# Direct copies of the first heads, a fifth slot, and a new order of work ahead of the first attention score

## The diff under test

Rows of heads 0 and 1 that the first maxima need are copied from the part tiles straight into the stacks: queries by the SyncE queue, keys by GpSimd's. Pair 0 then loads only the other rows from DRAM. A fifth slot for parts lies where the weights of the first MLP product go later. In layers 0 and 1 the third parts of chunks 2 to 4 are formed by GpSimd, in the last layer all by VectorE. Loads go by pairs of heads, in a fixed order. The first pass's high maxima rows are issued by ScalarE's queue, its low rows by GpSimd's. TensorE computes two value tiles (four in the last layer) before the maxima and the others between them, and waits for the mask rows only at the first score. The last pass of a layer uses five PSUM banks for scores. The mask rows are stored ahead of the second half of the first layer's modulation.

```diff
-SLOTS = 4
+SLOTS = 5
+IN_PROB, IN_H, IN_RAW, IN_W1 = (0, 1), 2, 3, 4
...
+def score_bank(l, u):
+    first = units_before(l, TT * (len(PASSES[l]) - 1))
+    if u < first + 3:
+        return u % 3
+    return (first % 3, (first + 1) % 3, (first + 2) % 3, 4, 6)[(u - first) % 5]
...
-    spare = 4 if l == LAST else 2
+    spare = 0 if l == LAST else 2
...
-            n = 1 if p == 0 and kc in FIRST_SINGLE else full
+            if l == LAST:
+                n = 2 if p == 0 and kc < 4 else 1
+            else:
+                n = 1 if p == 0 and kc in FIRST_SINGLE else full
...
-    return (3, 0, 1, 2, 3)[e]
+    return (3, 0, 1, 2, 0)[e]
...
-            spread_mods(0, 1)
 
             sp.wait_ge(pool0, POOL0)
...
             sp.wait_ge(rows_stored, 32)
+            store_mods(0, 1)
...
+                def load_pair(i):
+                    for which in (0, 1):
+                        stack = k_stack if which else queries
...
+                            if i == 0:
+                                left = 1 - small
+                                dst, rows = dst[:, left:left + 1], rows[:, left:left + 1]
+                            sp.dma_start(dst, rows).then_inc(stack_loaded[i], 16)
+                def direct_queries(e, part):
+                    which, r0, heads, _ = first_block(l, 0)
+                    for head in range(2):
+                        row, first = r0 - CHUNKS[l][e] * P + head, LOW * head
+                        src = parts[e % SLOTS][row:row + (HD - 1) * heads + 1:heads, part:part + 1, 0:n]
+                        if part == 0:
+                            sp.dma_start(queries[first:first + 2 * HD, head, 0:n], src.broadcast_to([HD, 2, n])).then_inc(q_direct_loaded, 16)
+                        else:
+                            sp.dma_start(queries[first + 2 * HD:first + TERMS, head, 0:n], src[:, 0]).then_inc(q_direct_loaded, 16)
...
+                for e in (0, 1):
+                    store_high(e)
+                    store_low(e)
+                if l == LAST:
+                    wait_stored((0, 1))
+                    load_pair(1)
+                    load_pair(0)
+                    for e in (2, 3):
+                        store_high(e)
+                        store_low(e)
+                    wait_stored((2, 3))
+                    load_pair(2)
+                    load_pair(3)
+                    store_high(4)
+                    store_low(4)
+                    wait_stored([4])
+                    load_pair(4)
+                    load_pair(5)
+                else:
+                    wait_stored([0])
+                    load_pair(0)
+                    for e in (2, 3, 4):
+                        store_high(e)
+                        store_low(e)
+                    wait_stored([1])
+                    sp.wait_ge(neg_rows_loaded, 16 * (before("neg", l) + 2))
+                    load_pair(1)
+                    load_pair(2)
+                    if l == 0:
+                        load_mods(0, 1)
+                    wait_stored((2, 3, 4))
+                for p in range(1, len(PASSES[l])):
+                    load_neg(p)
+                    if l == LAST and p == 1:
+                        load_pair(6)
+                        load_pair(7)
+                    elif l < LAST and p + 2 < NH // 2:
+                        load_pair(p + 2)
...
+            def third_parts(l):
+                for e in range(2, NM):
...
+                    nc.gpsimd.tensor_tensor(parts[e % SLOTS][0:rows, 2, 0:cols], rest[e % 2][0:rows, 0:cols], parts[e % SLOTS][0:rows, 1, 0:cols],
+                                            ALU.subtract).then_inc(parts_done, 1)
...
+                if l != CROSS:
+                    first_keys(l)
+                    if l < LAST:
+                        third_parts(l)
+                    pool.wait_ge(rows_loaded, 32 * (l + 1 - (l > CROSS)))
+                    pool.wait_ge(aux_free, before("aux", l) + AUX[l].index(("split", 0)) + 1)
+                    for row, src in maxima_rows(l, 0, 1):
+                        pool.dma_start(row, src).then_inc(neg_low_loaded, 16)
...
-                    if e >= SLOTS:
-
-                        act.wait_ge(stored[e % SLOTS], stores(l, e % SLOTS, e - SLOTS + 1))
...
+                    act.wait_ge(neg_high_done, before("pass", l) + 1)
+                    for row, src in maxima_rows(l, 0, 0):
+                        act.dma_start(row, src).then_inc(neg_rows_loaded, 16)
...
-                else:
-                    queries_and_keys()
-                    pe.wait_ge(rows_loaded, 32 * (l + 1 - (l > CROSS)))
...
+                            if p == 0 and i == 0:
+                                pe.wait_ge(q_direct_loaded, 16 * before("q_direct", l + 1))
+                                pe.wait_ge(k_direct_loaded, 16 * before("k_direct", l + 1))
+                            if l == LAST and p == 0 and i == MAX_UNITS[l][0] // 2:
+                                pe.wait_ge(stack_loaded[1], pair_loads(l))
+                            if s > 0 and i % (2 * (t1 - t0)) == 0:
+                                pe.wait_ge(stack_loaded[h0 // 2], pair_loads(l))
...
+                            if p == 0:
+                                pe.wait_ge(neg_low_loaded, 16 * before("neg_low", l + 1))
+                                pe.wait_ge(rows_loaded, 32 * (l + 1 - (l > CROSS)))
+                                pe.wait_ge(stack_loaded[0], pair_loads(l))
...
-                    ahead = 4 if l < LAST else TT
+                    queries_and_keys()
+                    ahead = 4 if l == LAST else 2
                     for t in range(ahead):
-                        if t == 3:
-
-                            keep_awake(3, 9)
                         value_tile(t)
                     for i, item in enumerate(first):
                         auxiliary(item)
-                        if i + ahead < TT:
-                            value_tile(i + ahead)
+                        if ahead <= i + ahead - 1 < TT and i > 0:
+                            value_tile(i + ahead - 1)
                     pe.wait_ge(v_done, before("values", l + 1))
-                    keep_awake(2, 10)
+                    keep_awake(2, 5)
```

More of the change, by code:

```diff
@@ L117, in neg_row_loads, with hardware_neg_loads @@
     return 2 if t1 - t0 == TILES[l] else 2 * STAGE_HEADS[l]
+def hardware_neg_loads(l, p):
+    return neg_row_loads(l, p) // (2 if p == 0 else 1)
 GROUPS = [[(0, 2), (2, 4), (6, 4), (10, 4), (14, 2)]] * LAST + [[(h, 4) for h in range(0, NH, 4)]]
@@ L151, in c_last, with first_block @@
     return (what * NH + h1 - 1) // C_HEADS
+FIRST_CHUNK = [(0, 0)] * LAST + [(1, 0)]
+def first_block(l, which):
+    return [b for b in ROW_BLOCKS[l] if b[0] == which and b[3] == 0][0]
 def chunk_pieces(l, m):
@@ L172, in stores, with pair_loads @@
     return 32 * (n + sum(len(chunk_pieces(l, m)) for e, m in enumerate(CHUNKS[l][:chunks]) if e % SLOTS == slot))
[L175 to L185, removed]
+def score_bank(l, u):
[3 more added lines that the diff above has]
+    return (first % 3, (first + 1) % 3, (first + 2) % 3, 4, 6)[(u - first) % 5]
+def pair_loads(l):
+    return 64 * (l + 1 - (l > CROSS))
 FIRST_SINGLE = (0, 1, 3, 4)
@@ L234 @@
     "pass": [len(p) for p in PASSES],
-    "neg": [sum(neg_row_loads(l, p) for p in range(len(PASSES[l]))) for l in range(L)],
+    "neg": [sum(hardware_neg_loads(l, p) for p in range(len(PASSES[l]))) for l in range(L)],
+    "neg_low": [0 if l == CROSS else neg_row_loads(l, 0) // 2 for l in range(L)],
+    "q_direct": [0 if l == CROSS else 4 for l in range(L)],
+    "k_direct": [0 if l == CROSS else 6 for l in range(L)],
     "output": [0 if l == CROSS else STAGES[l] for l in range(L)],
@@ L374, in build_program @@
     stage.append(place("stage6", [P, T], F32, raw_region))
-    parts += [place(f"parts{i + 2}", [P, 3, T], BF16, where) for i, where in enumerate((h_region, raw_region))]
+    parts += [place(f"parts{i + 2}", [P, 3, T], BF16, where) for i, where in enumerate((h_region, raw_region, w1_region))]
     V = place("V", [P, TT, VCOLS], F32)
@@ L437, in build_program @@
         stored = [sem(f"stored{i}") for i in range(SLOTS)]
-        stack_loaded = [sem(f"stack_loaded{g}") for g in range(max(len(g) for g in GROUPS))]
+        q_direct_loaded = sem("q_direct_loaded")
+        k_direct_loaded = sem("k_direct_loaded")
+        neg_low_loaded = sem("neg_low_loaded")
+        neg_high_done = sem("neg_high_done")
+        wq_high = sem("wq_high")
+        stack_loaded = [sem(f"stack_loaded{g}") for g in range(NH // 2)]
         v_ready = sem("v_ready")
@@ L505, in q_of, with maxima_rows @@
             return (q_last if l == LAST else q_stack)[rows, head, cols]
+        def maxima_rows(l, p, j):
+            s, _, t0, t1 = PASSES[l][p]
+            n, heads = t1 - t0, STAGE_HEADS[l]
+            queries, at_once = (q_last if l == LAST else q_stack), heads if n == TILES[l] else 1
```

(154 more changed lines are left out.)

41 lines of the change are left out of this document (22 added, 19 removed).

## The program it belongs to

```python
ada = silu(c) @ W_ada + b_ada
shift1, scale1, gate1, shift2, scale2, gate2 = split(ada, 6)
h = layernorm(x) * (1 + scale1) + shift1
q, k, v = split_heads(h @ W_qkv + b_qkv)          # 16 heads of 18
attn = softmax(q @ k.T * 18 ** -0.5)
x = x + gate1 * ((attn @ v) @ W_proj + b_proj)
h = layernorm(x) * (1 + scale2) + shift2
x = x + gate2 * (gelu(h @ W_fc1 + b_fc1) @ W_fc2 + b_fc2)
```

## Baseline

| what | before |
|---|---|
| median of 3 runs (lowest to highest) | 1072.8 us (1067.19 to 1131.19) |
| the profiled execution: time, span of its slowest core | 1068.15 us, 1066.4 us |
| TensorE busy | 916.7 us (86%) |
| VectorE busy | 664.6 us (62%) |
| ScalarE busy | 515.1 us (48%) |
| GpSimd busy | 208.5 us (20%) |
| chain that ended last: TensorE, VectorE, DMA, SyncE queue | 60%, 17%, 12%, 4% |

### One profiled run, no edit

How to read it: one execution, slowest core, us unless ns; L and a number is a source line. 1 busy time by engine, 2 the same in 40 slices (tenths; PEclk the granted TensorE clock), 3 DMA queues, 4 the chain that set the end, 5 groups by cost and what they waited for, 6 DMA issues and landing times.

```text
span 1066.4 us, 15375 instructions; the slowest of 8 cores (1050.4 to 1066.4 us)
## 1 busy us (share of the span) xinstructions
PE 916.7 (86%) x6162; PEld 516.9 (48%) x6162; DVE 664.6 (62%) x1090; ACT 515.1 (48%) x906; POOL 208.5 (20%) x211
## 2 busy tenths in 40 slices
PE   1867999999889997899999988998379889975877
PEld 1552222222368875222222247886368778862237
DVE  3555899996193666589999538373063664646733
ACT  1322477778723532357877854232105153332663
POOL 3006720000020000770000000002287000005730
PEclk9988999999998997899999999999559999986998
DMA  7375520000140036451000034105821400145400
GB/s 163 58 203 143 135 99 1 1 1 2 45 133 1 1 54 198 133 155 58 1 2 2 1 87 98 13 1 134 143 80 48 122 35 1 16 144 151 111 1 12
DMA packets 33883, 74.20 MB, mean 70 GB/s; under 512 B 5587, under 2 KB 9887, under 8 KB 33812
## 3 DMA queue, kind: packets, MB, share of 16 engines
q1 hardware_dynamic: 28020, 56.01, 19.7%
q0 software_dynamic: 5792, 17.21, 7.1%
HBM read 56.74 MB, written 16.31 MB: 68 GB/s over the span
## 4 chain that ended last, share of the span: by engine, by line
PE 60%; DVE 17%; DMA 12%; SPq 4%; ACT 4%; issue 2%; POOL 0%; DVEq 0%; ACTq 0%; POOLq 0%
PE ps L1406 14%; PE ps L1657 11%; PE ps L1643 10%; DVE maxima L1252 7%; PE ps L1614 6%; DMA k_stack<-parts_scratch 3%; PE ps L1753 3%; PE ps L1755 3%; PE ps L1754 3%; DMA parts_scratch<-parts 2%; SPq L605 2%; PE ps L1392 2%; PE ps L1529 2%; ACT prob L990 2%; DMA q_last<-parts_scratch 2%
## 5 line engine op out<-in xcount | busy, mean ns | idle before, releaser
L1252 DVE TENSOR_REDUCE maxima<-ps 128x2 f32<-128x1024 f32 x288 | 340.4, 1222 | 86.0 <-PE ps L1614 85.5
L990 ACT ACTIVATE prob<-ps 128x512 f32<-128x512 f32 x576 | 313.9, 598 | 142.1 <-PE ps L1643 140.2
L1657 PE MATMUL ps<-prob,V 128*32 128x512 f32 (+1 forms) x1280 | 176.0, 567 | 0.6 <-ACT prob L990 0.4
L1643 PE MATMUL ps<-q_stack,k_stack 118*128 118x512 bf16 x512 | 160.4, 385 | 9.7 <-ACT prob L990 6.1
L1614 PE MATMUL ps<-k_stack,q_stack 54*128 54x512 bf16 x608 | 97.8, 392 | 20.0 <-DMA k_stack<-parts_scratch 12.3
L1643 PEld LDWEIGHTS ps<-q_stack,k_stack 118*128 118x128 bf16 x512 | 36.4, 97 | 154.5 <-ACT prob L990 132.9
L1009 ACT ACTIVATE hid<-ps 128x512 f32<-128x512 f32 (+1 forms) x63 | 35.7, 567 | 89.6 <-PE ps L1406 78.0
L1753 PE MATMUL ps<-w_hi,hid_hi 128*128 128x288 f32 x234 | 71.3, 305 | 0.0
L1614 PEld LDWEIGHTS ps<-k_stack,q_stack 54*128 54x128 bf16 x608 | 24.6, 93 | 92.8 <-issue 41.2
L1754 PE MATMUL ps<-w_hi,hid_lo 128*128 128x288 f32 x234 | 69.0, 295 | 0.0
L1755 PE MATMUL ps<-w_lo,hid_hi 128*128 128x288 f32 x234 | 69.0, 295 | 0.0
(11 more groups left out here) (177 smaller groups left out, 1545.1 us busy)
## 6 DMA issues: line engine op xcount, KB each, us to landing
k_stack<-parts_scratch SPq DMA_DIRECT2D x48, 216.0 KB
q_stack<-parts_scratch SPq DMA_DIRECT2D x32, 216.0 KB
ada_tile<-ada_w SPq DMA_DIRECT2D x3, 1944.0 KB
raw<-w_fc POOLq DMA_DIRECT2D x12, 432.0 KB, 5.1
parts_scratch<-parts SPq DMA_DIRECT2D x16, 288.0 KB
raw<-w_fc POOLq DMA_DIRECT2D x12, 384.0 KB, 5.3
raw<-w_qkv SPq DMA_DIRECT2D x8, 432.0 KB, 11.9
heads_scratch<-stage SPq DMA_DIRECT2D x6, 504.0 KB
```

The lines of the kernel that those rows point to most:

```text
L990: nc.scalar.activation(prob[:, turn % 2, k], ps[:, u % 3], ACT.Exp, scale=ATTN_SCALE).then_inc(exp_done, 1)
L1252: nc.vector.reduce_max(dst, ps[:, bank:bank + 2], AX_X).then_inc(aux_free, 1)
L1643: ins = nc.tensor.matmul(ps[:, u % 3, j * width:(j + 1) * width], k_stack[0:SROWS, head, kc * P:(kc + 1) * P], q_of(l, slice(0, SROWS), he ...
L1657: ins = nc.tensor.matmul(ps[TILE_HEADS * j:TILE_HEADS * (j + 1), 7, 0:width], V[:, kc, head * VW:head * VW + TILE_HEADS], prob[:, turn % 2 ...
```

## Measured

Run time went down by 3.8%.

The kernel went from a median of 1072.8 us to 1029.3 us (1027.46 to 1081.48), 43.5 us less. The ratio is 0.9619, with a 95% interval of 0.9591 to 0.9646.

The account below looks back on a forecast made before the run. Transfers, not an engine, were taken to bound the front of each direct attention layer, from split to first exponential. The sum was 1072.8 - 15 (layer 0) - 11 (layer 1) - 14 (last) = about 1033 us, range 1017 to 1052.

Parts of the forecast that it names:

- 15 us for layer 0: Layer 0's first exponential, at 88.47 us before, should come near 73.5 us: 15 us saved.
- 11 for layer 1: Layer 1's front, with no mask stores ahead of it and its first exponential at 430.07 us before: 11 us saved.
- Transfers set the end, not an engine: From the split of queries and keys to the first exponential of each direct attention layer, transfers set the end.
- The size of the front: Split to first exponential: 15 us saved in layer 0, 11 in layer 1; layer 0's first maximum from about 69 to 57 us.
- The eight maxima: The eight maxima ahead of the first exponential stay; their rows then go out on two other queues.
- The turns keep their pace in layers 0 and 1: Turns after the front keep their pace in layers 0 and 1, so what the front saves stays saved.
- the slower way that the forecast named: GpSimd third parts and small transfers delay stores; later pairs stall every early pass, near 1080 us; slower by over 2%: 0.03.
- Five score banks are worth about 1 us, in the last layer: Of the 14 us forecast for the last layer, about 1 us was for the five score banks.
- The last layer, 14 us: Last layer: maxima start near 947 instead of 958.42 us, half the query-load waits go, banks about 1 us; 14 us in all.
- The 13.2 us of waits for query loads: Last layer, after the maxima start: TensorE waited 13.2 us for query loads; loads by pairs, started earlier, should remove half.

## Afterwards

### Why the prediction was right in its total, and wrong in three of its terms

The time was forecast as 1033 us, in a range of 1017 to 1052, and came out at 1029.3. The sum was 15 us for layer 0, 11 for layer 1 and 14 for the last. Measured, on the mean of the eight cores and from the first part of the split to the last exponential, it was 19.4 + 2.4 (the earlier start), 14.7 and 7.1.

**"Transfers set the end, not an engine": right.** The main cause of the gain is that the front, from the first part of the split to the first exponential, no longer waits for transfers through DRAM and for the queue that issues them: 40.0, 36.8 and 44.5 us in layers 0, 1 and the last became 27.6, 28.1 and 31.0, which is 34.6 us of the 43.5. With the direct copies of the first heads alone taken out, the first maximum came 9.1, 9.7 and 3.4 us later and the kernel took 1047.6 us instead of 1029.3. With the direct copies, the fifth slot and the separate queues for the maxima rows all taken out, the front was 30.3 us longer and the time 1052.5 us. The direct copies are the largest of the three. The fifth slot alone was worth 13.9 us and the queues 10.1 us, but the three overlap and can't be added. In the time the three together are 23.3 of the 43.5 us: without them the kernel was still 19.2 us faster than the kernel before (1071.7 us beside it); 5.4 us is what the five score banks give when put into the kernel before alone. The wait for the mask rows, 4.2 us ahead of the first maximum of layer 0 on the mean of the cores, is gone too; it was not put back alone.

**The size of the front: near in layer 0 and in the last, too large in layer 1.** The first exponential of layer 0 was to come 15 us earlier and came 14.9 us earlier on the mean of the cores (84.6 to 69.7 us). Layer 1 was put at 11 us, and its front lost 8.7. The first maximum of layer 0 was put at 57 us and came at 54.47 us on core 3; VectorE started it without a wait. The eight maxima did stay.

**"The turns keep their pace in layers 0 and 1": wrong.** After the first exponential these layers became another 6.9 and 6.0 us shorter. About half is a wait inside the first passes: in the kernel before, TensorE stopped there for the keys of the next pair of heads. Its timeline, core 3, layer 0:

```profile
97.60 1.67 PE L1614 MATMUL ps<-k_stack,q_stack 54*128 54x512 bf16 x8 [3.80 <-DMA k_stack<-parts_scratch]
```

In the changed kernel core 3 waits there for VectorE alone, twice 0.3 us. On the mean of the cores, TensorE's waits for transfers from the first exponential to the last maximum fell from 4.1 and 4.0 us to 0.3 and 1.0 in layers 0 and 1. So the slower way that the forecast named, pairs of later heads that arrive after they are wanted, did not come about; these waits became shorter. From the first exponential to the last maximum layer 0 took 166.5 us instead of 170.3 and layer 1 167.5 instead of 170.4. With the direct copies, the fifth slot and the separate queues all taken out this stayed short (167.0 us in both), so it comes from what was left in that kernel: loads by pairs, third parts on GpSimd, order of value tiles and mask rows. Which of them was not separated.

**"Five score banks are worth about 1 us, in the last layer": wrong in place and size.** In the last layer they bring nothing: put into the kernel before alone, they left its last maximum to last exponential at 13.9 us. In layers 0 and 1 the last pass has four scores a turn. With three banks the fourth waits for an exponential and a turn takes 2.39 us; with five it takes 1.97 us. From the last maximum to the last exponential each of the two layers became 3.1 us shorter. Put into the kernel before alone, the five banks took it from 1071.7 to 1066.3 us. I had placed the saving in the layer whose turns are the shortest, without looking at which turns showed the wait.

**The last layer, 14 us: wrong by half.** Its front became 13.5 us shorter, near the 13 forecast beside the banks, but not by the steps forecast. The first maximum was to come 11 us earlier and came 7.2 us earlier after the first part (21.4 to 14.2 us). The 13.2 us of waits for query loads were read as lying behind the first maximum; 5.8 of them lie ahead of it, as TensorE's timeline before shows (core 2):

```profile
957.70 1.04 PE L1614 MATMUL ps<-k_stack,q_last 54*128 54x512 bf16 x4 [5.82 <-DMA q_last<-parts_scratch]
```

Half of them was to go; in the changed kernel no wait for query loads is left, and TensorE waits 2.0 us for keys in their place (mean of the cores).

Then the turns gave 6.4 us back: 47.3 us from first to last exponential became 53.7. Its maxima after, on VectorE (core 3):

```profile
937.05 4.62 DVE L1398 TENSOR_REDUCE maxima<-ps 128x2 f32<-128x1024 f32 x4 [7.16 <-PE ps L1764]
...
951.53 1.23 DVE L1398 TENSOR_REDUCE maxima<-ps 128x2 f32<-128x1024 f32 x1 [0.32 <-PE ps L1764]
953.07 1.22 DVE L1398 TENSOR_REDUCE maxima<-ps 128x2 f32<-128x1024 f32 x1 [0.32 <-PE ps L1764]
```

and before, in the wait for the first maxima rows (core 2):

```profile
972.81 4.62 DVE L1252 TENSOR_REDUCE maxima<-ps 128x2 f32<-128x1024 f32 x4 [3.89 <-PE ps L1614]
```

Before, those four maxima of the second pass ran ahead of the first exponential at 980.05 us. The change plans none there, so all 24 later ones fall into the turns, at one each 1.54 us: 4 x 1.54 = 6.2 us, beside 6.2 us more from the first exponential to the last maximum (33.5 to 39.6). A part of the 6.2 us measured is waiting, though: TensorE waited for transfers in that stretch for 1.8 us before and for 2.6 us after (mean of the cores). Without these waits it took 31.6 and 37.0 us, and 36.5 to 36.6 us in the four kernels in which the direct copies, the fifth slot, the queues or all three were taken out and the plan of the maxima stayed. So the plan cost about 5 us. In those four kernels the waits were 0.0 to 0.4 us: where the first exponential comes early, some of the gain returns as a wait. This is read from traces and the plan; no run changed the plan alone. On core 3 the keys of the second pass landed only at 936.27 us (a chain piece of 5.17 us from 931.10), after the first exponential at 934.69, so there these maxima could not have run earlier in this order of loads.

So what comes after the first exponential in layers 0 and 1 was put too small by 12.9 us (6.2 of them the banks), the last layer too large by 6.9 and layer 1's front too large by 2.3. That the total is near is in part luck, as they cancel.

### What to carry to other kernels

When a stage starts with a round trip through DRAM, find the few rows that the first consumer needs and copy those directly; then look for the next gate beside it (a slot that a store holds, a queue with stores ahead of a small transfer), since one that is left closed keeps much of the loss: of three such gates, undoing any one cost 10.1 to 18.3 us and all three together 23.3. Work that was placed in a wait as filler has to be placed anew when the wait goes, or it lands on the path (read from the traces of the last layer here, not run alone). Look for a saving where the trace shows the wait, in the turns that have it, not where the diff speaks of it.

### What was not expected of the hardware

A transfer of maxima rows of 1 KB took 4.06 us at the end of the front of layer 0, while the DMA engines moved 241 GB/s (core 3, 54.5 to 71.7 us); when the SyncE queue issued them behind the stores instead, the last rows needed 1.58 us, with the DMA engines at 2 GB/s by then (core 5, 68.8 to 70.5 us). The rows of 1 KB that GpSimd issued there took 3.4 us from issue to landing (median of two). The Trainium skill (DMA: Bandwidth & Descriptors, Anatomy of one DMA) gives about 2.0 us as the fixed cost of a transfer on GpSimd's path, nearly the same for any size; here, beside the stores and loads, it was 3.4 us, and the measurement decides.

The granted clock of TensorE rose with the shorter front. From the first maximum to the first exponential it was 0.73, 0.69 and 0.51 of full speed in layers 0, 1 and the last before, and 0.89, 0.83 and 0.80 after (mean of the eight cores; each is a mean over time of the two levels, 1.2 and 2.4 GHz). The stretch from the first maximum to the first exponential, layer 0 on core 3, before:

```profile
64.70:84.50 19.80, 15.68 (x70) 10.99 (x70) 12.54 (x13) 1.81 (x5) 5.47 (x6) 0.68 0.59 183
```

and after (TensorE, its loads, VectorE, ScalarE, GpSimd busy; granted clock; DMA share, GB/s):

```profile
54.50:71.70 17.20, 13.39 (x72) 9.06 (x72) 12.52 (x14) 4.04 (x11) 4.49 (x4) 0.81 0.75 241
```

TensorE does two instructions more in 2.29 us less busy time, at 0.81 of full speed instead of 0.68; after, it follows a stretch with TensorE busy for 10.37 of 10.90 us, before, one with 15.09 of 21.70. So part of the gain between the first maximum and the first exponential may be the clock's, in the last layer above all; that was not run alone.
